# FP4 feed-forward: the norm in feature rows, and another order of small steps in the experts

**Trace summary.** The page is one execution under the profiler, slowest core; times in us unless marked ns, Lnnn a source line. Parts: engine busy times, 40 slices in busy tenths (PEclk is TensorE's granted clock), DMA queues, the critical chain, the costliest instruction groups (busy, mean ns, idle before and its releaser), DMA issues. The chain is left out here.

```text
span 2339.0 us, 44145 instructions
## 1 busy us (share of the span) xinstructions
PE 1976.2 (84%) x13907; PEld 1370.3 (59%) x13907; DVE 1723.0 (74%) x3616; ACT 1218.8 (52%) x2352; POOL 660.1 (28%) x524
## 2 busy tenths in 40 slices
PE   4775999999959999999999997899989996467665
PEld 2443666666647667766776675666666664344443
DVE  5665888888757666776677674887788876689986
ACT  2443555555555556656665653556556553344442
POOL 0330000000035444544454452212121121244443
PEclk9997999999979999999999998999999998687877
DMA  6664222222100000000000000000000000101110
GB/s 208 171 179 118 79 74 80 73 80 74 44 1 1 1 1 0 0 0 0 0 0 0 0 1 1 1 0 0 0 0 0 0 0 0 36 37 40 40 40 23
DMA packets 113075, 82.00 MB, mean 35 GB/s; under 512 B 14249, under 2 KB 105633, under 8 KB 112385
## 3 DMA queue, kind: packets, MB, share of 16 engines
q1 hardware_dynamic: 109144, 75.09, 10.9%
q10 hardware_dynamic: 3880, 6.28, 0.8%
HBM read 49.83 MB, written 27.30 MB: 33 GB/s over the span
## 5 line engine op out<-in xcount | busy, mean ns | idle before, releaser
L1146 POOL TENSOR_TENSOR b_hidlow<-b_hid,b_hidhigh 128x512 fp32r<-128x512 f32 x272 | 350.4, 1288 | 402.8 <-ACT b_hidhigh L1184 402.8
L1315 DVE TENSOR_TENSOR b_gu<-b_act_g,b_u 128x512 f32<-128x512 f32 x256 | 174.2, 681 | 170.3 <-ACT b_act_g L1204 170.2
L876 ACT ACTIVATE a_prob<-a_t 128x512 f32<-128x512 f32 x384 | 208.4, 595 | 170.2 <-PE a_t L757 170.2
L1204 ACT ACTIVATE b_act_g<-b_g 128x512 f32<-128x512 f32 x272 | 162.7, 598 | 220.3 <-PE b_c L1102 205.0
L915 DVE TENSOR_REDUCE a_negmax<-a_s 128x4 f32<-128x1024 f32 (+1 forms) x192 | 234.4, 1222 | 43.3 <-PE a_s L731 41.1
L1184 ACT CAST b_hidhigh<-b_hid 128x512 fp32r<-128x512 f32 x272 | 167.5, 616 | 52.0 <-DVE b_hid L1324 52.0
L1113 PE MATMUL b_out<-b_hidhigh,b_wdhigh 128*128 128x512 f32 x272 | 155.6, 572 | 30.0 <-DVE xT L1330 28.6
L1324 DVE TENSOR_TENSOR b_hid<-b_gu,b_c 128x512 f32<-128x512 f32 x256 | 174.2, 680 | 4.2
L1673 POOL TENSOR_TENSOR c_adtu<-upto,c_adt 128x512 f32<-128x512 f32 x64 | 64.7, 1041 | 258.3 <-DVE c_adt L1752 258.3
L688 POOL COPY a_vst<-v 128x256 f32 (+1 forms) x32 | 12.8, 400 | 415.3 <-PE a_oT L782 415.3
L1508 PE MATMUL c_p<-wconv,c_hpad 128*128 128x256 f32 x512 | 122.5, 389 | 0.0
(11 more groups left out here) (337 smaller groups left out, 4990.7 us busy)
## 6 DMA issues: line engine op xcount, KB each, us to landing
parts_q<-a_partq SPq DMA_DIRECT2D x128, 128.0 KB, 2.3
a_qst<-parts_q SPq DMA_DIRECT2D x128, 128.0 KB
a_kst<-parts_k SPq DMA_DIRECT2D x256, 48.0 KB
parts_k<-a_partk SPq DMA_DIRECT2D x48, 128.0 KB, 2.4
a_kst<-parts_k SPq DMA_DIRECT2D x128, 32.0 KB
d_xg<-xT SPq DMA_DIRECT2D x16, 256.0 KB, 2.3
d_mod<-modrows SPq DMA_DIRECT2D x16, 256.0 KB, 3.2
out<-xT SPq DMA_DIRECT2D x16, 256.0 KB, 2.0
```

The costliest lines, as they stand in the source:

```text
L876: nc.scalar.activation(out, src, ACT.Exp, scale=float(HD) ** -0.5).then_inc(exp_done, 1)
L1146: nc.gpsimd.tensor_tensor(hidp[1][:, slot, :], hid[:, (p + s) % 2, :], hidp[0][:, slot, :].bitcast(F32), ALU.subtract).then_inc(hlow_done, 1)
L1204: nc.scalar.activation(act_g[:, (p + s) % 2, :], ps_g[(p + s) % 2][:], ACT.Silu).then_inc(silu_done, 1)
L1315: nc.vector.tensor_tensor(gu[:, (p + s) % 2, :], act_g[:, (p + s) % 2, :], ps_u[(p + s) % 2][:], ALU.mult).then_inc(gu_done, 1)
```

**Old kernel.**

| | before |
|---|---|
| time, median of 3 (lowest to highest) | 2346.21 us (2345.46 to 2347.13) |
| the profiled execution's own time | 2341.15 us |
| its span | 2339.0 us |
| mean granted TensorE clock | 0.939 |
| busy: PE, DVE, ACT, POOL | 1976.2, 1723.0, 1218.8, 660.1 us |
| experts, 690 to 1435 us: PE, DVE, ACT busy; clock | 692.09, 515.50, 442.87 us; 0.97 |
| FP4 stage, 2000 to 2339 us: PE, DVE, ACT busy; clock | 223.71, 282.97, 129.41 us; 0.80 |

**Task.**

```python
def _layernorm(x, axis=-1, eps=1e-05):
    m = jnp.mean(x, axis=axis, keepdims=True)
    v = jnp.var(x, axis=axis, keepdims=True)
    return (x - m) / jnp.sqrt(v + eps)
# h = layernorm(x) * (1 + scale) + shift, with scale and shift of each sequence

# layer 0: 32 routed experts of width 64, 6 of them per token, and shared ones
g = xf @ gu[:I].T
u = xf @ gu[I:].T
o = jax.nn.silu(g) * u @ dn.T          # times the token's weight, summed

# layer 1: the FP4 feed-forward, width 352
def fp4_quant_dequant(x):              # blocks of 16 along the last dimension
    scale = jnp.maximum(jnp.max(jnp.abs(xb), axis=-1, keepdims=True) / 6.0, 1e-12)
    xn = xb / scale
    idx = jnp.searchsorted(_MID, jnp.abs(xn))
    return _GRID[idx] * jnp.sign(xn) * scale
# down(quant(silu(quant(h) @ quant(wg).T) * (quant(h) @ quant(wu).T)))
```

**Change tried.** In the FP4 stage the norm is computed in feature rows by the helpers that the other stages use (`norm_centre_pe` and so on): squares summed by a matmul, the root's inverse spread by transposes, the scale and the shift of a sequence as ScalarE's per-partition operands. The result is turned to token rows by four transposes (`turn_h`), and the quantiser reads it from PSUM. The gather of x, the modulation rows in DRAM and their broadcast go. The order of the steps in the FP4 bodies is another. In the experts, `turn` comes one pair later, `diagonal` and `residual` come ahead of `hidden` of pair 2, and ScalarE does a one-column Silu behind each root and each sigmoid.

```diff
@@ experts, TensorE and ScalarE
-                between = {} if last else {0: centre, 1: var, 3: spread, 5: route, 15: turn}
+                between = {} if last else {0: centre, 1: var, 3: spread, 5: route, 16: turn}
...
+            def silu_table():
+                nc.scalar.activation(unused[:], k.epsc[:], ACT.Silu)
...
             def deviation(i, s):
                 norm_std_act(nc, k, act, ln, i + 1, ps_col)
+                silu_table()
...
                 nc.scalar.activation(score[:], ps_route, ACT.Sigmoid).then_inc(sig_done, 1)
+                silu_table()
...
@@ experts, VectorE
                 for p in range(NP):
-                    hidden(i, s, p, router)
+                    if p == 2 and not last:
+                        diagonal(i + 1, 1 - s)
                     if p == LAG - 1 and not first:
                         residual(i - 1)
+                    hidden(i, s, p, router)
                     if not last:
-                        if p == 2:
-                            diagonal(i + 1, 1 - s)
-                        elif p == 3:
+                        if p == 3:
                             divide(i + 1, 1 - s)
...
@@ FP4 stage, TensorE
             def centre(i):
-
-                pe.wait_ge(x_loaded, 16 * (i + 1))
+                norm_centre_pe(nc, k, ln, k.xT[:, ds(i * GROUP, GROUP)], ps_x[:])
+
+            def var(i):
+                norm_var_pe(nc, k, pe, ln, i + 1, ps_col)
+
+            def spread(i):
+                norm_spread_pe(nc, k, pe, ln, i + 1, ps_x[:])
+
+            def turn_h(i):
+                pe.wait_ge(h_ready, i + 1)
                 for t in range(TILES):
-                    last = nc.tensor.matmul(ps_x[:, t * P:(t + 1) * P], xg[:, t * P:(t + 1) * P], k.centre[:],
-                                            start=True, stop=True)
-                last.then_inc(centred, 1)
+                    last = nc.tensor.transpose(ps_x[:, t * P:(t + 1) * P], hT[:, t * P:(t + 1) * P], k.ident[:])
+                last.then_inc(ht_ready, 1)
...
             def body(i, first=False, left=2):
                 pe.wait_ge(xqT_done, i + 1)
                 gate_up(i, 0)
+                if left:
+                    centre(i + 1)
                 gate_up(i, 1)
                 if left:
-                    centre(i + 1)
+                    var(i + 1)
                 gate_up(i, 2)
                 gate_up(i, 3)
+                if left:
+                    spread(i + 1)
                 if not first:
                     turn_hidden(i - 1, 1)
                     down(i - 1)
+                if left:
+                    turn_h(i + 1)
                 turn_hidden(i, 0)
                 if left:
                     turn_x(i + 1)
...
@@ FP4 stage, ScalarE
+            def scale_square(i):
+                act.wait_ge(ln["centred"], i + 1)
+                if not isinstance(i, int) or i > 0:
+                    act.wait_ge(ht_ready, i)
+                norm_scale_act(nc, k, ln, i, ps_x, 1, 1)
+                norm_square_act(nc, act, ln, i + 1, ps_x[:], ln["centred"])
 
             def deviation(i):
-                act.wait_ge(centred, i + 1)
-                for t in range(TILES):
-                    ch.link(nc.scalar.activation(sq[:], ps_x[:, t * P:(t + 1) * P], ACT.Square,
-                                                 accum_out=var[:, t:t + 1]))
-                nc.scalar.activation(rstd[:], var[:], ACT.Sqrt, scale=1.0 / E, bias=k.epsc[:]).then_inc(std_done, 1)
+                norm_std_act(nc, k, act, ln, i + 1, ps_col)
+                nc.scalar.activation(unused[:], k.epsc[:], ACT.Silu)
+
+            def shift(i):
+                norm_shift_act(nc, k, act, ln, i + 1, i, hT, 1, 1, h_ready)
...
             def body(i, first=False, left=2):
-                ch.start(i + 1)
                 gate(i, 0)
+                if left:
+                    scale_square(i + 1)
                 gate(i, 1)
                 if left:
                     deviation(i + 1)
                 gate(i, 2)
                 gate(i, 3)
+                if left:
+                    shift(i + 1)
                 if not first:
                     turn_hidden(i - 1, 1)
                 turn_hidden(i, 0)
                 if left:
                     turn_x(i + 1)
-                ch.close()
...
@@ FP4 stage, VectorE
+            def inverse(i):
+                norm_inverse_dve(nc, dve, ln, i + 1)
+
+            def divide(i):
+                norm_divide_dve(nc, dve, ln, i + 1, ps_x[:])
+
+            def input_sum(i):
+                dve.wait_ge(ht_ready, i + 1)
+                quantise_to_sum(nc, link, ps_x[:], *(a[:] for a in xm), *(a[:] for a in xw)).then_inc(xf_done, 1)
...
             def body(i, first=False, left=2):
                 ch.start(i + 1)
-                hidden(i, 0)
+                gated(i, 0)
+                hidden_scale(i, 0)
                 if left:
-                    norm(i + 1)
-                hidden(i, 1)
+                    inverse(i + 1)
+                hidden_round(i, 0)
+                if left:
+                    divide(i + 1)
+                gated(i, 1)
+                if left:
+                    input_sum(i + 1)
+                hidden_scale(i, 1)
+                hidden_round(i, 1)
                 if not first:
                     residual(i - 1)
                 ch.close()
```

More of the change, by code:

```diff
@@ L158, in setup @@
     k.mod = sb("mod", [P, 2, 6, NB])
-    k.modrows = nc.dram_tensor("modrows", (NB, 2 * E), F32, kind="Internal").ap()
-    k.rows_stored = sem("mod_rows_stored")
     k.negA = sb("negA", [P, SSM_H])
@@ L184, in setup @@
         gate, size = lsb("s_gate", [P, NB]), lsb("s_size", [P, NB])
-        rows = lsb("s_rows", [NB, 2 * E])
         loaded, soon, xin = sem("s_loaded"), sem("s_soon"), sem("x_loaded")
         k.late, cleared = sem("s_late"), sem("selm_cleared")
-        rows_ready, rows_done = sem("mod_rows"), sem("mod_rows_done")
         silu_done, mod_ready, steps = sem("silu_c_done"), sem("mod_ready"), sem("setup_steps")
@@ L207, in _ @@
             start(sp, 0, LATE, k.late)
-            sp.wait_ge(rows_done, 1)
-            sp.dma_start(k.modrows, rows[:]).then_inc(k.rows_stored, 16)
-            sp.wait_ge(k.rows_stored, 16)
         @block.gpsimd
@@ L240, in _ @@
             last.then_inc(mod_ready, 1)
-            nc.tensor.matmul(ps_t[0:NB, 2, 0:2 * E], silu_c[1][:], wmod[1][:, 3 * E:5 * E], start=True, stop=True
-                             ).then_inc(rows_ready, 1)
             for w in range(2):
@@ L248, in _ @@
             pe.wait_ge(quant_done, 3)
-            pe.wait_ge(rows_done, 1)
             for c, (a, m) in enumerate(FCH):
@@ L272, in _ @@
             dve.sem_inc(quant_done, 1)
-            dve.wait_ge(rows_ready, 1)
-            nc.vector.tensor_copy(rows[:, 0:E], ps_t[0:NB, 2, 0:E])
-            nc.vector.tensor_scalar(rows[:, E:2 * E], ps_t[0:NB, 2, E:2 * E], 1.0, None, ALU.add).then_inc(rows_done, 1)
             dve.wait_ge(expA, 1)
@@ L293, in _, with quantise_scale @@
                 nc.vector.tensor_copy(k.f4d[0:m, c, :], ps_t[0:m, 2, c * P:(c + 1) * P])
-def quantise_to_sum(nc, link, w, am, sc, rs, xn, ex, tt):
-    p, n = w.shape[0], w.shape[1] // BLK
+def quantise_scale(nc, link, w, am, sc, rs, xn):
+    p, n = am.shape
     blocks = lambda a: a.rearrange("p (b c) -> p b c", c=BLK)
@@ L303, in quantise_to_sum, with quantise_round @@
     link(nc.vector.reciprocal(rs, sc))
-    link(nc.vector.tensor_tensor(blocks(xn), blocks(w), bc(rs.unsqueeze(2), [p, n, BLK]), ALU.mult))
+    return nc.vector.tensor_tensor(blocks(xn), blocks(w), bc(rs.unsqueeze(2), [p, n, BLK]), ALU.mult)
+def quantise_round(nc, link, xn, ex, tt):
     link(nc.vector.tensor_scalar(ex.bitcast(U32), xn.bitcast(U32), EXPONENT, None, ALU.bitwise_and))
@@ L308, in quantise_to_sum @@
     return nc.vector.scalar_tensor_tensor(tt, xn, BELOW, ex, ALU.mult, ALU.add)
+def quantise_to_sum(nc, link, w, am, sc, rs, xn, ex, tt):
+    link(quantise_scale(nc, link, w, am, sc, rs, xn))
+    return quantise_round(nc, link, xn, ex, tt)
 def quantise_from_sum(nc, link, w, sc, ex, tt):
@@ L1013, in experts @@
         full = lambda n: sb(n, [P, TILES, NEXP])
+        unused = sb("unused", [P, 1])
         score, sfc, eq, pre, wts = (full(n) for n in ("score", "sfc", "eq", "pre", "wts"))
@@ L1196, in body @@
             def body(i, s, first=False, last=False):
-                between = {} if last else {0: (scale_square,), 1: (deviation,), 4: (shift, high_h), 5: (score_all,), 15: (turn,)}
+                between = {} if last else {0: (scale_square,), 1: (deviation,), 4: (shift, high_h), 5: (score_all,), 16: (turn,)}
                 for p in range(NP):
@@ L1847, in fp4_ffn @@
         NX, NH = E // BLK, FI // BLK
[L1848 to L1851, removed]
+        hT, xq, xqT = sb("hT", [P, GROUP]), sb("xq", [P, TILES, E]), sb("xqT", [P, GROUP])
+        unused = sb("unused", [P, 1])
         xm = [sb(n, [P, TILES * NX]) for n in ("xam", "xsc", "xrs")]
```

(44 more changed lines are left out.)

**Effect.** Run time went up by 1.2%.

| | before | after |
|---|---|---|
| time, median (lowest to highest) | 2346.24 us (2345.46 to 2347.13) | 2373.66 us (2372.61 to 2375.82) |
| ratio, 95% interval | | 1.0118 (1.01 to 1.0135) |
| the profiled execution's own time | 2341.15 us | 2375.82 us |
| its span | 2339.0 us | 2373.7 us |
| mean granted TensorE clock | 0.939 | 0.928 |

The kernel is 27 us slower. That is the sum of two large movements of opposite sign. The first sum of the FP4 input (d_xtt) starts at 2000.7 us before and at 1935.1 us after: all stages up to there are 65.6 us shorter. From there to the end it takes 338.3 us before (2339.0 - 2000.7) and 438.6 us after (2373.7 - 1935.1): 100.3 us longer. The two give the 34.7 us between the spans of the profiled executions; the one of the kernel before was 5 us shorter than its median, so that the medians lie only 27 us apart.

What follows compares the result with a forecast made beforehand. It took the FP4 stage to be bound by a loop of dependent work, 20.3 us per group of 512 columns, and the experts by TensorE. Sum: 2346 + 80 - 28 = 2398 us, range 2362 to 2432.

Steps and rivals of the forecast that it cites:

- VectorE loses 1.5 us of work per group in the FP4 stage: FP4 stage, VectorE: scale operations (1.13 us) and shift (1.02 us) go, a divide (about 0.69 us) comes; 1.5 us less per group.
- a chain of 6.9 us from the divide: FP4 stage: next group's quantiser waits through shift, ScalarE's copies, down and four transposes, 6.9 us, with only gated(i,1) for VectorE.
- The new order costs 6.1 us per group with down at the slow pace, 4.4 at the full clock: FP4 stage, net cost per group: +6.1 us, or +4.4 with down at full clock; +66 to +91 us for 15 groups, say +80.
- The centre ahead of the second tile costs 1 us, and 0.4 us come back at the loop's other end: FP4 stage, TensorE: centre ahead of gate_up(i,1) delays the first half by about 1 us; some 0.4 us return at loop's other end.
- the slow case: FP4 stage: down not at the full clock, net +6.1 us per group, the +91 us end for 15 groups.
- In the experts 25 to 30 us go: Experts, TensorE's waits for residual (28.6 us) and cparts (27.9 us): residual moves ahead 1.4 us of work, turn later; 25 to 30 us go.
- The early Silu table changes little: Experts, ScalarE: the early silu table changes little; no size given.
- Both terms: The forecast's two sums: FP4 stage loses 80 us, experts gain 28 us.

**Why the prediction was right in its sign, and where its sizes were off.**

The main cause of the measured outcome is one place in TensorE's order of the FP4 stage. The turn of the normed input to token rows stands behind the down projection of the group before. That projection waits for two copies of ScalarE, and these wait for the shift of the new group. VectorE, which has the longest list of the stage, therefore does nothing for 5.98 us in a group of 27.3 us. With the down projection put behind the turn and nothing else changed, the kernel took 2283.2 us instead of 2373.7, 90 us less. Against the loss of the FP4 stage stand 66.9 us that the new order of the experts gained: with the experts' part alone the kernel took 2278.9 us. The FP4 part cost 94.7 us on top, and the sum is 27 us slower.

Point by point:

- *VectorE loses 1.5 us of work per group in the FP4 stage.* Right: its busy time in that stage fell from 282.3 to 256.1 us, 1.7 us in each of 15 groups. It bought nothing, as VectorE got 6 us of waiting in exchange.
- *The new order makes the quantiser wait for a chain of 6.9 us from the divide (shift 0.8, copies 1.0, down 4.3, transposes 0.7).* Right: in the trace after, that chain runs from 2192.07 to 2198.88, 6.8 us, with the down projection at 4.43 us and a granted clock of 0.63. The Trainium skill ("TensorE: Matmul & The Clock Gate", "What's actually happening") says that the array's clock is gated by how busy TensorE has lately been, at 1.2 or 2.4 GHz. The trace agrees as far as it goes: down follows 2.9 us without a matmul and starts slow.
- *The new order costs 6.1 us per group with down at the slow pace, 4.4 at the full clock, so 66 to 91 us for 15 groups, say 80.* The way was right, the size too small: the FP4 part cost 94.7 us. The middle of the two cases was taken, but down ran slowly in every group in which it stood in the chain (4.2 to 4.5 us), so the slow case, 91 us, was the one that came about. The last few us are in the next point.
- *The centre ahead of the second tile costs 1 us, and 0.4 us come back at the loop's other end.* Right for the centre itself, and incomplete. The second product starts 3.2 us behind the first, and 2.2 us with the centre alone put back behind the second tile, where the kernel took 2352.4 us, 21 us less. But the first product is late too: it starts 7.8 us behind the end of the input's last sum (2202.58 to 2210.34) where it was 6.7 us (2183.96 to 2190.62). TensorE had waited 5.6 us for the quantised input, its clock was at 0.50, and the input's transposes took 1.12 us instead of 0.66 and the centre 1.9 us. The second product comes 10.9 us behind the sum where it was 8.6 us: 2.3 us lost in all, and the trace shows none of it regained. The prediction had no term for this slow stretch.
- *In the experts 25 to 30 us go.* This term was the most mis-sized; it was 66.9 us. The prediction took the move of the residual for the 1.4 us of the work that it passes, and left part of the two waits standing. In fact all 44.7 us of both went (28.6 us over 15 waits, 12 of them of 2.1 us, and 27.9 less the first group's 11.8). It also counted waits alone. Behind 10 of the 12 waits of 2.1 us TensorE ran at 0.57 to 0.67 of its clock for the next 4 us, and its busy time over the same 3058 matmuls fell from 687 to 666 us once all waits were gone. With the residual's move alone it was 668 us, and the kernel took 2297.7 us, 48 us less for waits of 28.6 us in all. With the early Silu alone, also at a mean clock of 1.00, it was 672 us; so some 16 of the 21 us go with the clock. The other 5 us are not longer matmuls, as their mean durations agree in the traces at 672 and 666 us; the records of neighbouring ones overlap less. The 30 waits that stand in the one trace alone are the likely place, at 0.2 us each, which was not tried by itself.
- *The early Silu table changes little.* Right in this change: the order without it took 2279.6 us, with it 2278.9. Alone it was worth 18.6 us, though by another way than a table load of 1.28 us taken out of the chain. The next Silu could not start before the early load and the one-column Silu were through, so it came about 0.5 us sooner. The wait shrank from 2.1 to 1.6 us, and no slow stretch followed it.

Both terms were too small, 15 us on the loss and 39 us on the gain; so the time fell 24 us below the forecast of 2398 us. That it lies inside the range of 2362 to 2432 us is partly luck, as the errors partly cancelled.

**What to carry to other kernels.**

When a step is moved to another engine's list, walk that list from the step's input to its output and add what stands ahead of it, with what each of those waits for: 0.7 us of transposes behind a 4.4 us matmul that nobody needed yet cost 90 us in one stage of 16 groups. A wait of TensorE should be priced with the stretch behind it: here 28.6 us of waits were worth 48 us. Two remedies for the same wait do not add up (18.6 us and 66.2 us alone, 66.9 us together), so find out which is needed before keeping both.

**What the runs showed of the hardware.**

- After a wait of 2.08 us in a stretch that was otherwise dense, TensorE's granted clock was 0.62 and then 0.53 for 4 us. It fell so behind 10 of the 12 waits of this length and stayed at 1.00 behind the other two; behind the 14 waits of 1.58 us at the same place, with the early Silu alone, it stayed at 1.00 each time.
- The table load of ScalarE took 1.28 us, and the root followed at once (load at 2186.21, root at 2187.51 us in the trace after). The Trainium skill ("ScalarE: Activation LUTs", "What ACT_TABLE_LOAD costs") gives 1283 ns for the load, which agrees, and 1380 ns of drain for each switch on top, which this trace does not show; the measurement decides.
- In the changed kernel VectorE's scaling of a hidden half (128x704) took 1.34 us where it met GpSimd's last step of the input, and 0.89 us elsewhere:

```profile
2204.00 1.06 POOL L312 TENSOR_TENSOR d_xq<-d_xtt,d_xsc 128x512 f32<-128x512 f32 x1
2204.46 1.34 DVE L291 TENSOR_TENSOR d_hxn<-d_hid,d_hrs 128x704 f32<-128x704 f32 x1
```

The new order brings this meeting about, for 0.45 us per group. In the kernel before, the same step of GpSimd met a smaller operation of VectorE, the scale of the hidden half (128x44), which took 0.71 us there and takes 0.55 us now; so the net price is about 0.3 us. That the engines slow each other is read from the overlap and was not tried by itself.
